# The values of an attention step in one burst of seven blocks instead of three and four

### What is the reference?

```python
q = q.reshape(B, T, 2 * H, hd).transpose(0, 2, 1, 3)      # 32 heads of 4
k = k.reshape(B, T, 2 * H, hd).transpose(0, 2, 1, 3)
v = v.reshape(B, T, H, 2 * hd).transpose(0, 2, 1, 3)
att = jnp.where(causal, q_k_scaled, -jnp.inf)
att = jax.nn.softmax(att, axis=-1).reshape(B, H, 2, T, T)
att = att[:, :, 0] - lambda_full * att[:, :, 1]
out = jnp.einsum('bhts,bhsd->bhtd', att, v)
```

### What does the change do?

`VALUE_TICKS` says at which place u which of the seven value blocks of the step before are multiplied.

```diff
 TURN_TICK = 5
-VALUE_TICKS = {2: (0, 1, 2), 7: (3, 4, 5, 6)}
+VALUE_TICKS = {5: tuple(range(7))}
```

### What did one profiled run look like?

The page is one execution under the profiler, slowest core; times in us unless marked ns, Lnnn a source line. Parts: engine busy times, 40 slices in busy tenths (PEclk is TensorE's granted clock), DMA queues, the critical chain, the costliest instruction groups (busy, mean ns, idle before and its releaser), DMA issues.

```text
span 494.4 us, 9632 instructions
## 1 busy us (share of the span) xinstructions
PE 452.0 (91%) x3804; PEld 361.5 (73%) x3804; DVE 338.7 (69%) x868; ACT 238.3 (48%) x416; POOL 148.4 (30%) x200
## 2 busy tenths in 40 slices
PE   6598899999999999999998999989979999999951
PEld 3396576666666677668996689968968988988841
DVE  7358979878788866637552222185789779778797
ACT  3521566666666585461103620377446556466400
POOL 7000332323354421200000000036175595484210
PEclk9679999999999999999999999999999999999975
DMA  6961111111010002200000000200012021020001
GB/s 201 266 203 21 46 26 42 28 35 34 24 46 24 3 2 95 67 0 1 1 1 0 1 0 1 87 1 1 21 59 70 23 76 54 23 74 13 1 0 42
DMA packets 24316, 21.20 MB, mean 43 GB/s; under 512 B 4864, under 2 KB 22768, under 8 KB 24272
## 3 DMA queue, kind: packets, MB, share of 16 engines
q1 hardware_dynamic: 20816, 18.76, 12.6%
q10 hardware_dynamic: 3456, 1.83, 1.5%
HBM read 15.73 MB, written 4.72 MB: 41 GB/s over the span
## 4 chain that ended last, share of the span: by engine, by line
PE 74%; DVE 19%; ACT 3%; issue 2%; ACTq 1%; DMA 1%; SPq 0%; DVEq 0%
PE bank L1569 9%; PE bank L1295 8%; DVE neg_max L900 7%; PE duo L1247 6%; PE bank L1507 5%; PE duo L1538 4%; PE bank L1280 4%; PE duo L1539 4%; PE duo L1535 4%; PE duo L1507 4%; PE bank L1212 3%; PE duo L1451 3%; PE duo L1251 2%; PE duo L1397 2%; DVE probs L1096 2%; PE duo L1349 2%
## 5 line engine op out<-in xcount | busy, mean ns | idle before, releaser
L556 ACT ACTIVATE probs<-bank 128x512 f32<-128x512 f32 x160 | 87.7, 600 | 53.3 <-PE bank L1280 52.0
L900 DVE TENSOR_REDUCE neg_max<-duo 128x2 f32<-128x1024 f32 (+2 forms) x96 | 96.8, 1036 | 12.4 <-PE duo L1251 12.2
L694 POOL TENSOR_SCALAR_AFFINE_SELECT probs<-probs 128x512 f32<-128x512 f32 x64 | 40.4, 635 | 119.5 <-ACT probs L556 119.5
L609 ACT ACTIVATE probs<-duo,columns 128x512 f32<-128x512 f32 x64 | 44.1, 689 | 53.1 <-PE duo L1539 43.8
L1569 PEld LDWEIGHTS bank<-wo_e,probs 128*128 128x128 f32 x512 | 59.4, 192 | 4.0 <-issue 2.9
L1569 PE MATMUL bank<-wo_e,probs 128*128 128x128 f32 x512 | 60.0, 276 | 2.3 <-DVE probs L1096 2.3
L1096 DVE SCALAR_TENSOR_TENSOR probs<-probs 128x512 f32<-128x512 f32 x64 | 53.9, 880 | 1.6 <-ACT probs L612 0.8
L612 ACT ACTIVATE probs<-duo,bgh 128x512 f32<-128x512 f32 x64 | 44.1, 689 | 0.7 <-PE duo L1539 0.7
L715 POOL CAST fold<-early 128x512 fp32r<-128x512 f32 x8 | 6.1, 783 | 117.7 <-DMA early<-in_Wig 117.7
L1295 PE MATMUL bank<-probs,v_now 128*32 128x128 f32 (+2 forms) x896 | 41.3, 322 | 0.0
L995 DVE TENSOR_REDUCE xneg<-duo 128x3 f32<-128x462 f32 (+1 forms) x48 | 27.0, 582 | 14.8 <-PE duo L1399 14.4
(11 more groups left out here) (225 smaller groups left out, 927.9 us busy)
## 6 DMA issues: line engine op xcount, KB each, us to landing
stacks<-scratch SPq DMA_DIRECT2D x16, 128.0 KB, 2.1
v_all<-in_Wig SPq DMA_DIRECT2D x4, 512.0 KB, 4.5
wo_e<-in_Wo_e SPq DMA_DIRECT2D x8, 256.0 KB, 2.8
early<-in_Wig SPq DMA_DIRECT2D x4, 512.0 KB, 4.5
scratch<-early SPq DMA_DIRECT2D x6, 256.0 KB, 4.9
x_both<-scratch SPq DMA_DIRECT2D x32, 32.0 KB, 1.9
x2Tr<-scratch SPq DMA_DIRECT2D x32, 32.0 KB, 1.9
rows_e<-in_rows_e SPq DMA_DIRECT2D x8, 128.0 KB, 3.6
```

Source lines behind the costliest of these rows:

```text
L556: nc.scalar.activation(to, source, ACT.Exp).then_inc(S["exp_done"], 1)
L609: nc.scalar.activation(gelu[:, f, :], bank[UP_BANK[f % 2][0]], ACT.Gelu, bias=bi[:, e, f:f + 1]).then_inc(S["gelu_done"], 1)
L694: nc.gpsimd.affine_select(out=blocks, in_=blocks, compare_op=ALU.is_ge, fill=0.0, base=0, pattern=[[0, QT], [1, P]], channel_multiplier=-1 ...
L900: nc.vector.tensor_reduce(neg_max[:, s % 2, heads[0]:heads[-1] + 1, qt], source, AX.X, ALU.max, negate=True).then_inc(S["slot_free"], 1)
```

### What were the times without the change?

| | before |
|---|---|
| median of 3 runs | 501.03 us (497.74 to 507.28) |
| the profiled execution, time | 496.48 us |
| its span | 494.4 us |
| TensorE (PE) busy | 452.0 us, 91% |
| VectorE (DVE) busy | 338.7 us, 69% |
| ScalarE (ACT) busy | 238.3 us, 48% |
| chain that ended last | PE 74%, DVE 19% |
| mean granted TensorE clock | 0.968 |

### Faster or slower?

Slower: a run takes 2.0% more time than it did.

The median is 509.56 us (508.47 to 510.56, four runs), against 503.43 us (497.74 to 507.28) for the kernel before, run beside it. The ratio is 1.0203, 95% interval 1.0136 to 1.0271: slower, and whether by more than 2% stays open. Some runs of a kernel take longer at a lower granted TensorE clock (for the kernel before, 507.66 us at a mean of 0.946 against 496.40 at 0.969); the ratios leave them out and the medians hold them, so the difference of the two medians, 6.1 us, is the poorer measure.

A forecast was written before the change was run, and what follows sets the result against it. TensorE was taken to bound the thirteen bodies holding maxima and values; seven at 0.75 us and six at 0.4 us more summed to 7.7 us, with 508.5 us forecast, slower by 1.5%, range 502.5 to 514.

The forecast's parts named there:

- TensorE's wait for VectorE at the third and fourth slots: Loop bodies with maxima and values: without the 1.22 us burst ahead, the fourth slot waits 0.8 us for the second's reduction.
- 0.75 us more in an even body: Even loop bodies without a turn of outputs, seven of them: 9.05 us instead of 8.30.
- 0.4 in an odd one: Odd loop bodies with a turn of outputs, six of them: 0.4 us more each, the fifth slot's wait being covered.
- 7.7 us in all: Thirteen loop bodies with maxima and values: 7 x 0.75 + 6 x 0.4 us longer.
- one burst has one start less: Each loop body: one start of a burst goes, saving perhaps 0.1 us.
- the fifth slot's wait in odd bodies: Behind the turn of outputs in odd bodies: a wait of 0.38 us, covered by the longer burst.
- The last bodies, without maxima, should not change.: Bodies at the end of the loop, without maxima slots: no change in time.
- 0.4 us of slack: Kernel before, even body: VectorE ends the second slot's reduction at 122.04, the fourth slot begins at 122.45.

The follow-up runs named there:

- all at 2: Against the change: all seven value blocks in one burst at u = 2 instead of u = 5; 503.04 us, ratio 1.0094.
- both short bursts late: Against the change: two bursts, three blocks at u = 5 and four at u = 7; 512.67 us, ratio 1.0285.
- half maxima: Against the change: reductions of the first two maxima slots over half of their keys; 498.18 us, ratio 0.9983.
- second burst at 5: Against the kernel before: only the second burst moved, from u = 7 to u = 5; 502.90 us, ratio 1.0114.

### Why was the prediction right, but for one step?

The measured 509.56 us lies in the forecast range of 502.5 to 514 us, near its 508.5, but one step of the prediction missed. The time came so near partly by luck: the forecast was a rise of 7.5 us on a median of 501.03, and the ratio makes the rise about 10 us. The setting, for what follows: in each body of the loop TensorE writes six slots of maxima on two PSUM tiles in turn, and VectorE reduces each before its tile is written again; the change moves the first three blocks of values from u = 2, ahead of the third slot, and the other four from u = 7, into one burst behind the fourth slot.

- The main cause of the longer time is TensorE's wait for VectorE at the third and fourth slots, and it was forecast as it came: between 70 and 165 us TensorE sat idle ahead of maxima slots for 7.5 us until VectorE was done, against 0.5 before, and the loop up to the last reduction of maxima grew by 8.1 us. In the kernel before, a burst of 1.22 us stood ahead of the third maxima slot, and VectorE used it to reduce the first two; taken away, the third and fourth slots wait for those reductions. The prediction put the fourth slot 3.95 us behind the start of the sixth slot's reduction; the trace has 3.97 (103.34 to 107.31).
- That this wait is the cause in the loop was shown both ways. With the first two reductions halved in the changed kernel (half of the keys left out of these maxima), an odd and an even body took 16.68 us instead of 18.45; the same halving in the kernel before left them at 17.46. And two short bursts at u = 5 and 7 kept the waits (18.95 us), while one long burst at u = 2 did without them (17.69 us).
- The sizes held, in part because errors offset each other. Forecast: 0.75 us more in an even body, 0.4 in an odd one, 7.7 us in all. Measured: 0.71 and 0.28 in bodies that hold nothing else, which would make 6.7 us, and 8.1 us up to the last reduction of maxima: three bodies with other work in them took 31.9 us instead of 28.8, 1.4 us more than by these sizes. That one burst has one start less was forecast at 0.1 us; it was 0.14 (2.45 to 2.31 us).
- The prediction argued that the burst behind the turn of outputs would cover the fifth slot's wait in odd bodies. With the second burst alone moved to u = 5, the odd body took 8.84 us instead of 9.16: it does.
- The step that failed: "The last bodies, without maxima, should not change." They were put at nothing for having no maxima slots. From the last reduction of maxima to the turn of the second sequence's outputs they took 43.7 us instead of 39.3, and with the last three bodies put back to u = 2 and 7 they took 39.3 us again. The trace puts the 4.4 us in four places: 1.1 us where the first burst had stood ahead of work that needs VectorE's results (TensorE now waits 0.32 and 0.84 us for them), 0.5 us that goes with waits for VectorE's reductions of the cross-attention's maxima, 1.2 us in the last body, where the rows of these maxima come late (TensorE waits 1.38 us), and 1.6 us at half the clock behind that. The sum is shown by putting the bursts back; the parts are read from the traces, and no run takes one of them away alone.
- In the profiled pair these are 8.1 + 4.4 = 12.5 us, of which 0.5 are given back later; the span grew by 12.0. The ratio of the runs, 1.0203, makes about 10 us of 500. How much of the 4.4 us a median run pays is open: with the last bodies put back the ratio was 1.0168 (1.0097 to 1.0238), and the two runs that it rests on took 505.82 and 506.85 us, against 508.47 to 510.56 for the change, from runs that were not made side by side.

The Trainium skill ("PSUM — Partial Sum Buffer", section "Engine vs sequencer instructions") states that VectorE's queue is strictly first in, first out. The trace agrees: in the second of the last bodies VectorE sat idle for 2.49 us, until 199.44, in front of the chunk behind the burst, while the outputs that it was to work on next (L864) had been turned by 196.69 us; they were taken up at 200.0, behind the reduction of that chunk.

### What carries over to other kernels?

Work on the bounding engine that needs nothing from its partner is also the time in which the partner catches up: before moving it, add up what the other engine must finish between the slot ahead and the first slot that needs its tile back. Here 0.4 us of slack stood against 1.22 us taken away. Then read each stretch of the loop by itself, the last iterations above all, where the same place in the order stands before other work.

### What was not expected of the hardware?

The granted TensorE clock fell to half for at least 3.4 us just behind the last bodies in each of the five profiles with values moved there (the change, all at 2, both short bursts late, half maxima, second burst at 5), and in none of the three with values at u = 2 and 7 there. In the change TensorE had been busy 3.10 of 5.00 us ahead of it; 1.38 us of the idle time were the wait for the late rows of maxima. A matmul of 512 columns then took 0.43 us in the chain instead of 0.23:

```profile
215.01 0.43 PE duo L1478
...
217.99 0.23 PE duo L1478
```

Over this stretch TensorE's delay against the kernel before grows from 10.9 to 12.5 us, so 1.6 of the 4.4 us in the last bodies are the clock's.

The Trainium skill ("TensorE: Matmul & The Clock Gate", section "Terms") puts the penalty of a throttled stretch at its length times one minus the share of pulses passed; 3.4 us at one half gives an estimate of 1.7 us, and the trace agrees with its 1.6 us.

The same five profiles have the late rows of maxima in common. In each a small VectorE conversion just ahead of them (L1000 or L1001) fell beside GpSimd's L718 and took 1.14 to 1.27 us, ending as the GpSimd work ended; TensorE then waited 1.29 to 1.99 us. In the other three L718 started no earlier than the second conversion, and neither took over 0.52 us. That GpSimd's work stretches the conversion was not tested by a run of its own.
